# Latent attention regrouped: four heads of both sequences per group, 64x64 score products, one bank for values, probabilities and their product

## The edit

A group becomes four heads (a quarter) of both sequences of a tile. Keys and values are projected as two sets of three 256-column products, one set per sequence. The copied queries need no block-diagonal layout: one activation on 128 partitions replaces two on 64. The scores are eight products with 64 contracted dimensions and 64 output rows; the two heads of a pair (r) read different partitions and write different banks (3 and 4, one tensor of 1024 columns), the two sequences (q) write different output rows. Four small mask products come ahead of them. The product with v moves from bank 6 to bank 5, so that value, probabilities and this product take turns in one bank. With that the orders change: on TensorE the product with v is the first work of a step and the values the last before the keys; on ScalarE the copy of the values comes after the exponentials instead of before them; on VectorE the copy of the product (oT) comes right after the peaks. Bank 6 is handed to the ternary stage in place of bank 4.

```diff
-def perceiver(m, banks, late, c, a, xres, ctx_rows, context_mv, context_rstd, context_rstd_done, w_h, w_l,
+def perceiver(m, banks, ps_s, late, c, a, xres, ctx_rows, context_mv, context_rstd, context_rstd_done, w_h, w_l,
               share, slot, slots_done, sorted_y, experts_out):
...
-    G, HALF = 4 * NT, INNER // 2
+    G, HALF, QUARTER = 4 * NT, INNER // 2, INNER // 4
     OUT_LAG = 13
...
     qk_n = m.sb("qk_n", [P, 3, HALF])
-    kT = m.sb("kT", [P, 2, 4, P])
...
-    q_diag = m.sb("q_diag", [P, 2, 4, 2, P])
-    v = m.sb("v", [P, 4, HALF])
+    kT = m.sb("kT", [P, 2, 2, 2, P])
...
+    qT = m.sb("qT", [P, 2, 4, P])
+    v = m.sb("v", [P, 4, 2, QUARTER])
     neg_peak = m.sb("neg_peak", [P, 2, 4])
...
-    ps_kq, ps_s = banks[0:3], banks[3]
-    ps_vp, ps_o, ps_t = banks[5:8]
+    ps_kq, ps_t = banks[0:3], banks[7]
+    ps_vp = ps_o = banks[5]
+    scores = ps_s[:].rearrange("p (r x) -> p r x", r=2)[:, :, 0:2 * P].rearrange("p r (u n) -> p r u n", u=2)
...
         "probs_normed", "probs_turned", "probsT_copied", "o_made", "o_copied", "y_made", "x_done"))
-    LOADED, READY = 16 * 4, 3
+    LOADED, READY = 16 * 4, 2
...
     def gpsimd_start(pool):
-        pool.memset(q_diag[:], 0.0).then_inc(ready, 1)
         pool.wait_ge(slots_done, 1)
...
             act.wait_ge(scores_done, g - 1)
-        act.copy(kT[:, g % 2].rearrange("p u n -> p (u n)"), ps_t[:]).then_inc(kT_copied, 1)
+        act.copy(kT[:, g % 2].rearrange("p b u n -> p (b u n)"), ps_t[:]).then_inc(kT_copied, 1)
...
                     act.wait_ge(scores_done, 2 * (pair - 1))
-                for h in range(2):
-                    r = slice(h * S, (h + 1) * S)
-                    act.activation(q_diag[r, hb, :, :, h * S:(h + 1) * S],
-                                   ps_t[r, :].rearrange("p (u q n) -> p u q n", u=4, q=2),
-                                   ACT.Identity, scale=qk_gain[r, :]).then_inc(q_copied, 1)
+                act.activation(qT[:, hb].rearrange("p u n -> p (u n)"), ps_t[:], ACT.Identity,
+                               scale=qk_gain[:]).then_inc(q_copied, 1)
             else:
...
             g, b = s - 7, (s - 7) % 2
-            act.wait_ge(v_made, g + 1)
-            if g >= 4:
-                act.wait_ge(o_made, g - 3)
-            act.copy(v[:, g % 4], ps_vp[:]).then_inc(v_copied, 1)
             act.wait_ge(peaks_done, g + 1)
...
             for u in range(4):
-                act.activation(probs[:, b, u], ps_s[:, u * P:(u + 1) * P], ACT.Exp,
+                act.activation(probs[:, b, u], scores[:, u // 2, u % 2, :], ACT.Exp,
                                bias=neg_peak[:, b, u:u + 1],
                                accum_out=sums[:, b, u:u + 1]).then_inc(probs_done, 1)
+            act.wait_ge(v_made, g + 1)
+            if g >= 4:
+                act.wait_ge(o_made, g - 3)
+            act.copy(v[:, g % 4].rearrange("p b n -> p (b n)"), ps_vp[:]).then_inc(v_copied, 1)
         if live(s, 5, G) and (s - 5) % 2 == 0:
...
             dve.wait_ge(scores_done, g + 1)
-            dve.tensor_reduce(neg_peak[:, b], ps_s[:].rearrange("p (u n) -> p u n", u=4), AX.X,
+            dve.tensor_reduce(neg_peak[:, b].rearrange("p (r u) -> p r u", r=2), scores, AX.X,
                               ALU.max, negate=True).then_inc(peaks_done, 1)
+        if live(s, 9, G):
+            g = s - 9
+            t, quarter = g // 4, g % 4
+            dve.wait_ge(o_made, g + 1)
+            if g % 4 == 0 and t >= 2:
+                dve.wait_ge(y_made, t - 1)
+            dve.tensor_copy(oT[:, t % 2, 2 * quarter:2 * quarter + 2].rearrange("p u b n -> p (u b n)"),
+                            ps_o[:, 0:4 * S]).then_inc(o_copied, 1)
         if live(s, 8, G):
...
             dve.bn_stats(stats[:, b, :], xres[:, t, :]).then_inc(norm_steps, 1)
-        if live(s, 9, G):
-            g = s - 9
-            t, half, q = g // 4, (g // 2) % 2, g % 2
-            dve.wait_ge(o_made, g + 1)
-            if g % 4 == 0 and t >= 2:
-                dve.wait_ge(y_made, t - 1)
-            dve.tensor_copy(oT[:, t % 2, 4 * half:4 * half + 4, q, :],
-                            ps_o[:, 0:4 * S].rearrange("p (u n) -> p u n", u=4)).then_inc(o_copied, 1)
         if live(s, 4, G):
...
         if g % 2 == 0:
-            pe.wait_ge(q_copied, 2 * (g // 2 + 1))
+            pe.wait_ge(q_copied, g // 2 + 1)
         else:
...
             pe.wait_ge(ready, READY)
+        if live(s, 9, G):
...
+            g, b = s - 9, (s - 9) % 2
+            pe.wait_ge(probsT_copied, g + 1)
+            for u in range(2):
+                for q in range(2):
+                    for r in range(2):
+                        mm = pe.matmul(ps_o[r * D1:(r + 1) * D1, (2 * u + q) * S:(2 * u + q + 1) * S],
+                                       v[:, g % 4, q, u * P + r * D1:u * P + (r + 1) * D1],
+                                       probsT[:, b, 2 * r + u, q * S:(q + 1) * S], start=True, stop=True)
+            mm.then_inc(o_made, 1)
         if live(s, 5, G):
...
                 turn_keys(pe, g)
-        if live(s, 7, G):
-            g = s - 7
-            t, half, q = g // 4, (g // 2) % 2, g % 2
-            first = W_KV + INNER + half * HALF
-            if g >= 2:
-                pe.wait_ge(probsT_copied, g - 1)
-            elif g >= 1:
-                pe.wait_ge(v_copied, g)
-            three(pe, ps_vp[:], keys_of(z_h, t, q), keys_of(z_l, t, q), slice(first, first + HALF)).then_inc(v_made, 1)
-        if live(s, 9, G):
...
-            g, b = s - 9, (s - 9) % 2
-            pe.wait_ge(probsT_copied, g + 1)
-            if g >= 1:
-                pe.wait_ge(o_copied, g)
-            for u in range(4):
-                for h in range(2):
-                    mm = pe.matmul(ps_o[h * D1:(h + 1) * D1, u * S:(u + 1) * S],
-                                   v[:, g % 4, u * P + h * D1:u * P + (h + 1) * D1],
-                                   probsT[:, b, u, h * S:(h + 1) * S], start=True, stop=True)
-            mm.then_inc(o_made, 1)
         if live(s, 2, G) and (s - 2) % 4 == 0:
...
             turn_keys(pe, s - 5)
+        if live(s, 7, G):
+            g = s - 7
+            t, quarter = g // 4, g % 4
+            first = W_KV + INNER + quarter * QUARTER
+            if g >= 2:
+                pe.wait_ge(o_copied, g - 1)
+            elif g >= 1:
+                pe.wait_ge(v_copied, g)
+            for q in range(2):
+                mm = three(pe, ps_vp[:, q * QUARTER:(q + 1) * QUARTER], keys_of(z_h, t, q), keys_of(z_l, t, q),
+                           slice(first, first + QUARTER))
+            mm.then_inc(v_made, 1)
...
             g = s - 3
-            t, half, q = g // 4, (g // 2) % 2, g % 2
+            t, half, quarter = g // 4, (g // 2) % 2, g % 4
             if g % 4 == 0:
...
             for keys, n in products(g):
-                b = n % 3
+                out = ps_kq[n % 3]
                 if n >= 3:
                     pe.wait_ge(kq_normed, n - 2)
-                first = (W_KV if keys else W_Q) + half * HALF
-                x_h, x_l = (keys_of(v, t, q) if keys else latents_of(v, t) for v in (z_h, z_l))
-                three(pe, ps_kq[b][:], x_h, x_l, slice(first, first + HALF)).then_inc(kq_made, 1)
+                if keys:
+                    first = W_KV + quarter * QUARTER
+                    for q in range(2):
+                        mm = three(pe, out[:, q * QUARTER:(q + 1) * QUARTER], keys_of(z_h, t, q), keys_of(z_l, t, q),
+                                   slice(first, first + QUARTER))
+                else:
+                    first = W_Q + half * HALF
+                    mm = three(pe, out[:], latents_of(z_h, t), latents_of(z_l, t), slice(first, first + HALF))
+                mm.then_inc(kq_made, 1)
         if live(s, 8, G):
...
             g, b = s - 6, s % 2
-            t, q, hb = g // 4, g % 2, (g // 2) % 2
+            t, hb = g // 4, (g // 2) % 2
             if g % 2 == 0:
-                pe.wait_ge(q_copied, 2 * (g // 2 + 1))
+                pe.wait_ge(q_copied, g // 2 + 1)
             pe.wait_ge(kT_copied, g + 1)
...
                 pe.wait_ge(probs_done, 4 * g)
-            for u in range(4):
-                pe.matmul(ps_s[:, u * P:(u + 1) * P], q_diag[:, hb, u, q], kT[:, b, u],
-                          start=u == 0, stop=False, skip_group_check=True)
-            pe.matmul(ps_s[:].rearrange("p (u n) -> p u n", u=4)[:, :, context_of(q)], c.ones_b[0:1, :],
-                      mask_row[:, 2 * t + q:2 * t + q + 1, :].broadcast_to([1, 4, S]),
-                      start=False, stop=True, skip_group_check=True).then_inc(scores_done, 1)
+            for q in range(2):
+                rows = slice(q * S, (q + 1) * S)
+                for r in range(2):
+                    pe.matmul(scores[rows, r, :, context_of(q)], c.ones_b[0:1, 0:S],
+                              mask_row[:, 2 * t + q:2 * t + q + 1, :].broadcast_to([1, 2, S]),
```

(17 more changed lines are left out.)

## The program it belongs to

```python
def latent_attention(ctx, latents, mask):          # 16 heads of 64, per sequence 64 + 64 keys
    xn, ln = layernorm(ctx), layernorm(latents)
    q = ln @ Wq
    k, v = split(concatenate([xn @ Wkv, ln @ Wkv]))
    q, k = rmsnorm(q, qn_g) / 8, rmsnorm(k, kn_g)  # per head
    sim = where(mask_or_latent, q @ k.T, -max)     # (16 heads, 64, 128)
    return softmax(sim) @ v @ Wout + bout
x = x + tanh(g_xattn[1]) * latent_attention(ctx_1024, layernorm(x), mask)
```

## Baseline

| | |
|---|---|
| profiled execution, its own time | 404.35 us |
| span of its slowest core | 402.6 us |
| spans of the eight cores | 396.1 to 402.6 us |
| busy, whole span | PE 79%, DVE 68%, ACT 64%, POOL 52% |
| busy from 265 to 290 us (25 us) | PE 23.84, ACT 21.23, DVE 21.21, POOL 17.49 |
| busy from 290 to 315 us (25 us) | PE 23.95, ACT 21.34, DVE 21.11, POOL 15.74 |
| granted TensorE clock, 190 to 365 us | 1.00 of full speed |
| granted TensorE clock, 365 to 403 us | 0.75 |
| the chain that ended last | PE 50%, ACT 17%, issue 11%, DVE 10%, POOL 8%, DMA 4% |

### One profiled run, no edit

One profiled execution on the slowest core, in us unless ns is written; L12 is line 12 of the kernel. 1 busy time (PEld: TensorE's weight loads), 2 busy tenths in 40 slices (PEclk: granted clock), 3 DMA queues, 4 the chain that ended last, 5 costly groups with the idle time before them and its releaser, 6 DMA issues.

```text
span 402.6 us, 8362 instructions; the slowest of 8 cores (396.1 to 402.6 us)
## 1 busy us (share of the span) xinstructions
PE 319.9 (79%) x2735; PEld 223.0 (55%) x2735; DVE 275.4 (68%) x686; ACT 258.7 (64%) x676; POOL 208.4 (52%) x237
## 2 busy tenths in 40 slices
PE   0779988611999999157699999999999999988752
PEld 0447566401577777014466667676676767665621
DVE  2278576777497787235577867888878896856563
ACT  0578767315466665025989897979889797986232
POOL 4478766653533330268575756757576474511130
PEclk9999898555899999758999999999999999999875
DMA  4622313272222421000000000000000000000000
GB/s 120 207 71 82 97 50 105 92 210 89 43 50 54 52 51 30 27 13 15 0 15 1 15 0 15 2 2 15 0 15 8 1 9 2 7 2 2 7 7 22
DMA packets 12224, 16.16 MB, mean 40 GB/s; under 512 B 1955, under 2 KB 9254, under 8 KB 12182
## 3 DMA queue, kind: packets, MB, share of 16 engines
q1 hardware_dynamic: 9718, 12.53, 10.6%
q0 software_dynamic: 1248, 2.56, 3.7%
q10 hardware_dynamic: 1216, 0.53, 0.5%
HBM read 13.05 MB, written 2.56 MB: 39 GB/s over the span
## 4 chain that ended last, share of the span: by engine, by line
PE 50%; ACT 17%; issue 11%; DVE 10%; POOL 8%; DMA 4%; ACTq 0%; POOLq 0%; DVEq 0%
PE bank L1281 4%; PE bank L840 4%; PE bank L841 4%; POOL perceiver_rnorm L1059 4%; PE bank L842 4%; ACT probs L1097 4%; PE bank L1318 4%; ACT perceiver_q_diag L1082 3%; PE bank L868 2%; PE bank L1239 2%; PE bank L1219 2%; PE bank L1207 2%; PE bank L1209 2%; ACT perceiver_squares L1108 2%; DMA ctx_rows<-ctx 2%
## 5 line engine op out<-in xcount | busy, mean ns | idle before, releaser
L1059 POOL TENSOR_TENSOR perceiver_rnorm<-perceiver_square_sums,half_pow 128x8 f32<-128x8 f32 x48 | 82.9, 1736 | 42.9 <-DVE perceiver_square_sums L1202 42.6
L1202 DVE TENSOR_REDUCE perceiver_square_sums<-perceiver_squares 128x8 f32<-128x512 f32 x48 | 31.5, 681 | 32.0 <-ACT perceiver_squares L1108 28.1
L1097 ACT ACTIVATE probs<-bank,perceiver_neg_peak 128x128 f32<-128x128 f32 x128 | 45.5, 372 | 0.4
L820 POOL DMA_INDIRECT experts_rows_blk<-z_out,row_of x23 | 22.2, 964 | 36.9 <-PE bank L850 25.5
L1318 PE MATMUL bank<-perceiver_kT,perceiver_q_diag 128*128 128x128 f32 x256 | 35.4, 281 | 4.0 <-ACT probs L1097 3.3
L1181 DVE SCALAR_TENSOR_TENSOR perceiver_qk_n<-perceiver_rnorm,bank 128x512 f32<-128x512 f32 x48 | 31.8, 681 | 8.8 <-POOL perceiver_rnorm L1059 8.8
L1108 ACT ACTIVATE perceiver_squares<-bank 128x512 f32<-128x512 f32 x48 | 27.7, 618 | 14.3 <-PE bank L1209 14.2
L1318 PEld LDWEIGHTS bank<-perceiver_kT,perceiver_q_diag 128*128 128x128 f32 x256 | 31.1, 191 | 7.2 <-issue 6.3
L1207 PE MATMUL bank<-w_h,perceiver_z_h 128*128 128x512 bf16 x80 | 31.7, 396 | 2.2 <-POOL perceiver_z_l L1053 2.2
L1208 PE MATMUL bank<-w_l,perceiver_z_h 128*128 128x512 bf16 x80 | 31.6, 395 | 0.0
L1209 PE MATMUL bank<-w_h,perceiver_z_l 128*128 128x512 bf16 x80 | 31.6, 395 | 0.0
(11 more groups left out here) (250 smaller groups left out, 884.2 us busy)
## 6 DMA issues: line engine op xcount, KB each, us to landing
attention_raw<-split_w SPq DMA_DIRECT2D x16, 480.0 KB, 3.5
sorted_y<-experts_rows_blk SPq DMA_DIRECT2D x23, 64.0 KB
ternary_raw<-tern_w SPq DMA_DIRECT2D x1, 768.0 KB, 6.2
z_out<-z_rows SPq DMA_DIRECT2D x8, 64.0 KB, 2.8
perceiver_w_out<-perc_out SPq DMA_DIRECT2D x1, 512.0 KB
out<-xres SPq DMA_DIRECT2D x8, 64.0 KB, 1.6
experts_rows_blk<-z_out,row_of POOLq DMA_INDIRECT x23
ctx_rows<-ctx ACTq DMA_DIRECT2D x1, 320.0 KB, 9.1
```

The costliest lines, as they stand in the source:

```text
L1059: pool.tensor_tensor(rnorm[:, b], square_sums[:, b], c.half_pow[:, 0:8], ALU.pow).then_inc(rnorm_done, 1)
L1097: act.activation(probs[:, b, u], ps_s[:, u * P:(u + 1) * P], ACT.Exp, bias=neg_peak[:, b, u:u + 1], accum_out=sums[:, b, u:u + 1]).then_in ...
L1202: dve.reduce_sum(square_sums[:, b], squares[:, b].rearrange("p (h d) -> p h d", d=D1), AX.X).then_inc(reduced, 1)
```

## Expected

TensorE was taken to bound the stage before, a TensorE-ScalarE ring after: 6.1 us per step against 5.6, 0.5 us times 32 gives 16 us on 405 us, or 421 us; range 403 to 437 us.

## On the chip

New time over old: 1.032, so slower.

The changed kernel takes 417.65 us (median of four runs, 416.82 to 419.34). Its ratio to the kernel before is 1.032, with a 95% interval of 1.028 to 1.037: slower by 3.2%, about 13 us. Two of the four runs of the kernel before were slow ones (418.2 and 418.5 us) and the ratio leaves them out; the other two took 403.92 and 404.92 us.

What follows compares the result with a forecast made beforehand.

Steps and rivals of the forecast that it cites:

- A new ring through the shared bank: TensorE and ScalarE, second attention stage: reordered copies, products and transposes wait on each other in turn; 5.85 us mean per step.
- TensorE bounds the stage before: Between 240 and 330 us TensorE is busy 24 of every 25 us; ScalarE and VectorE have 15% to spare.
- The 64x64 products cost 0.65 us instead of 1.10: Scores on TensorE, per group: small products on several array parts at once take about 0.65 us, against 1.10 us before.
- Four masks and split projections cost 0.1 us more each: TensorE, per group: some 0.1 us more for four masks and 0.1 us for split projections, leaving 0.25 us saved.
- The ring takes 5.4 us in an even and 6.3 us in an odd step, and the projection ahead of the values adds 0.3 us per step: Step time of the changed stage: 5.4 us even, 6.3 us odd, about 0.3 us more for the output projection; 6.1 us.
- its own 5.85: Forecast mean of even and odd steps, in us, before the output projection's 0.3 us; it exceeds today's 5.6 us.
- 5.6 us per step today: Stage of the kernel before: sixteen groups pass between 240 and 330 us, 5.6 us each; the change adds 0.5 us.
- The waits overlap, and the saved 0.25 us per group comes through, 397 us: Strongest opposite case: waits overlap more, TensorE stays the bound, 397 us; chance of faster by over 2% was 0.17.
- the missing 8 us: TensorE's forecast saving over 32 groups, at 0.25 us per group from cheaper scores less masks and split projections.

## Afterwards

### Why the prediction was right, and where its terms were off

The forecast was 421 us, slower, because of a ring between TensorE and ScalarE; 417.65 us was measured, 3.2% slower (interval 2.8 to 3.7%).

**The main cause.** The change reordered three lists so that one chain passes through both engines in every step: copied probabilities, product with v, transposes of queries or keys, their copy, exponentials, value copy, transposed probabilities, and again. Put into the kernel before alone, with all its large products and its own bank for the product with v, these orders cost 35 us (440.07 us, ratio 1.085), of which by the granted clock at most about 9 us are a lower TensorE clock. In the changed kernel, moving TensorE's blocks alone (product with v behind the first transposes, values ahead of the output projection) brought 417.65 us down to 403.64 us, ratio 1.001 [0.997, 1.005].

**"A new ring through the shared bank": the ring is right, the bank is not its cause.** With the product with v back in its own bank and the changed orders kept, the kernel before lost the same: ratio 1.085, against 1.086 with the shared bank. Values and transposed probabilities took turns in one bank in the kernel before already. And with the bank still shared, moving two TensorE blocks ended the loss.

**"TensorE bounds the stage before": borne out.** It was busy 24 of 25 us. After the change it was busy 21.6 of 25 us: it no longer bounded the stage, so its saved work could not shorten it.

**"The 64x64 products cost 0.65 us instead of 1.10": right.** They measured 0.66 us a group. The forecast rested on the first attention stage of the same trace, where 64x64 products overlapped.

**"Four masks and split projections cost 0.1 us more each": too much.** The four masks took 0.30 us a group against 4.2/15 = 0.28 us for the one of before. Splitting 512 columns into two of 256 cost nothing: matmuls of 512 columns started 0.22 us apart, those of 256 columns 0.11 us apart at the full clock. By these terms the saving is 0.42 us a group, not 0.25: the forecast undersized the gain too.

**"The ring takes 5.4 us in an even and 6.3 us in an odd step, and the projection ahead of the values adds 0.3 us per step": mechanism right, sizes mixed.** In the timeline of the slowest core the product with v opens each step (start us, us, engine, line):

```profile
264.00 0.69 PE L1230 MATMUL bank<-probsT,perceiver_v 128*64 128x64 f32 x16
...
277.89 0.69 PE L1230 MATMUL bank<-probsT,perceiver_v 128*64 128x64 f32 x16
283.88 0.69 PE L1230 MATMUL bank<-probsT,perceiver_v 128*64 128x64 f32 x16
```

The two that are left out start at 270.18 us, between the first and the second, and at 289.36 us, behind the third. The odd steps (query copy, key copy and two squares on ScalarE) took 6.18 and 5.99 us, the even one without projection (key copy and one square) 5.48 us, the even one with it 7.71 us. The forecast's 6.3 us for an odd step does not follow from its own terms: 5.3 us, less 0.6 for hidden transposes, plus three times 0.62, is 6.5. In the odd step from 277.89 us the key copy and the two squares took 0.48 and 0.97 us from start to start, 1.45 and not 1.86 us, which is why 6.3 came close. The even step was priced with a query copy that stands in the odd one. So the projection costs 7.71 - 5.48 = 2.2 us in every fourth step, 0.56 us per step, not 0.3: ScalarE waits 2.0 us for the values each time. The mean of the four steps was 25.36/4 = 6.3 us here and, from the first to the last peak reduction, 191.3/31 = 6.17 us over the stage, against the forecast 6.1. On the one core that kept the full clock it was 188.2/31 = 6.07 us. That the sum came out so near is in part luck: the projection was too small, its own 5.85 + 0.3 = 6.15 was rounded down to 6.1, and the lower clock stood in no term.

**"5.6 us per step today": too short.** Counting sixteen groups in 90 us rounds to a whole group. From the first to the last peak it is 178.1/31 = 5.75 us. So the difference was 0.43 us per step (6.17 - 5.75, before rounding) and not 0.5, and 0.43 x 31 = 13 us, not 16. This is the term that put the forecast 3 us high. Of the 13 us about 10 are the ring and about 3 the lower clock (an estimate from the core that kept the full clock: 188.2 us from first to last peak, 191.3 us in the mean).

**"The waits overlap, and the saved 0.25 us per group comes through, 397 us": it did not happen,** not even in the kernel that repaired the order: it came back to 403.64 us, level with the kernel before, and no further. Its TensorE was not full again (22.7 to 23.1 of 25 us), and the values waited up to 0.5 us for the copy of the product in their bank. What holds back the missing 8 us (13 us by the measured terms) was not isolated. The regrouping does pay where the chain binds: the orders in the kernel before took 439 us with the large products, and the change, which is the same orders and bank with the small ones, 418 us. Two query copies of 0.68 us become one in every odd step, 0.34 us per step, and scores shrink by 0.44 us where they lie on the chain: together up to 0.78 us per step or 24 us, beside the 21 us measured.

**What the forecast left out.** About 3 of the 13 us are the TensorE clock at the start of the stage; the rows are in the last section.

### What to carry to other kernels

When work on a saturated engine is made cheaper by reordering several engines' lists, follow one item round all lists before counting the saving: copy, product, transpose, copy, exponential, copy was 5.5 to 6.2 us long here, and the step can't be shorter than that. A block that needs the last result of another engine's step should not stand at the head of its own step; moved behind 0.6 us of independent transposes it gave 9 us back. A long block (here the 2.0 us projection, once in four steps) belongs behind whatever the other engine waits for next.

### What the runs showed of the hardware that was not expected

**A lower clock at the start of the stage.** In the kernel before, all cores had a granted clock of 1.00 between 200 and 220 us. In the changed kernel core 3 had it and core 5 did not (columns as in the stretches above; core 3 first, core 5 second):

```profile
200.00:220.00 20.00, 16.71 (x226) 12.35 (x223) 15.09 (x32) 14.90 (x46) 12.65 (x9) 1.00 0.02 5
```

```profile
200.00:220.00 20.00, 17.48 (x175) 12.48 (x174) 11.15 (x23) 12.52 (x40) 9.99 (x8) 0.75 0.03 9
```

Core 5 issued 175 matmuls where core 3 issued 226. Its timeline shows what TensorE did before (start us, us, engine, line):

```profile
199.52 0.70 PE L1311 MATMUL bank<-ident,probs_n 128*128 128x128 f32 x4 [2.55 <-ACT perceiver_v L1096]
...
200.51 1.13 PE L1332 MATMUL bank<-perceiver_kT,perceiver_qT 64*64 64x128 f32 x16
201.57 1.12 PE L1230 MATMUL bank<-probsT,perceiver_v 128*64 128x64 f32 x16
```

It had stood 2.55 us for the value copy; the longest such stand of core 3 there was 1.34 us. The same 16 score instructions then took 1.13 us instead of 0.67, and projections of 256 columns started 0.21 us apart instead of 0.11: the lower of the two levels (1.2 GHz of 2.4). The eight cores of this run fall into line:

| granted clock, 200 to 220 us | 1.00 | 0.97 | 0.96 | 0.93 | 0.86 | 0.85 | 0.79 | 0.75 |
|---|---|---|---|---|---|---|---|---|
| first to last peak, us | 188.2 | 190.2 | 190.2 | 191.4 | 192.3 | 192.3 | 193.1 | 193.0 |

So of the loss some 10 us are the ring at full clock (188.2 against 178.1 us), and if the ring took the same on every core, the clock is up to 5 us on the cores that it hit and 3 us in the mean. The kernel with only the values early had 1.00 there on all eight cores. The kernel with the two moved blocks did not: its core 2 stood the same 2.55 us for the value copy, its scores then took 1.13 us, and its granted clock from 200 to 220 us was 0.88. That kernel lost nothing all the same, so its repair is one of the order and not of the clock. That the wait caused the lower clock fits these rows, but no run isolated it.

**Halving a matmul was free.** Two matmuls of 256 columns cost what one of 512 does, weight loads included: 0.11 us each at the full clock, against 0.22 us.
